# The second head group's scores as pairs of 32-row fp32 matmuls, a reordered last chain and new orders on four engines

## What was changed

- The second group (q1, k1) gets no low parts and no stack. ScalarE copies q1 and k1 as fp32 into `wide`, and `scores_together` computes its scores as fp32 matmuls of 32 rows each, two at a time on neighbouring row groups and into two banks. Its 12 scores a batch become 6 such pairs; the first group's 12 stay as they are, and the stack DMAs carry one group instead of two. q1's and k1's banks are freed by ScalarE.
- Before the first batch the features come as q0, k0, q1, k1, and VectorE's first normalisation comes ahead of the low parts.
- After the last batch the orders on TensorE and VectorE change, with the counts of `keep_busy`. `final` waits for each group's gate by itself. The last batch's reduction is written token-major by swapping the operands, and VectorE reduces it from PSUM tile by tile, in place of ScalarE's copy, the matmul with `sums`, and one step of the digit split. The batch before it is packed into a score bank.
- The lists of the steady step are reordered on all four engines.

```diff
@@ -55,31 +55,32 @@
 TENSOR = """
-    score score sum score q1 q0 attend score gate0 score score k0 score final gate1 score score v1 k1 score score v2
-    attend red0 score score red1 score red2 zT score score attend logit score score red3 score v0 score attend score
-    score red4 tokT score red5 score attend attend
+    score score q0 score sum attend score score gate0 score final score q1 score k0 score score attend attend k1 score
+    score score v1 v2 score gate1 zT score score score red0 attend score logit red1 v0 red2 red3 tokT score score score
+    score attend score red4 red5 score attend
     """.split()
 SCALAR = """
-    exp sum exp q1 q0 exp exp gate0 k0 exp exp exp square gate1 exp v1 k1 exp v2 exp exp exp exp exp zT exp exp exp exp
-    sign exp exp v0 exp tokT exp exp packed exp
+    exp q0 exp sum exp exp gate0 exp exp exp exp square exp q1 k0 exp exp k1 exp v1 v2 exp gate1 exp exp zT exp exp exp
+    v0 exp sign exp tokT exp exp exp exp packed
     """.split()
 VECTOR = """
-    max max max inverse max max prod0 q1 q0 gate_old max inverse max max k0 max final prod1 variance prod2 max inverse
-    k1 max max max max max max max prod3 inverse max index inverse max max prod4 max prod5 inverse gate_new max max max
+    max max max inverse max max q0 gate_old max max max inverse final max prod0 inverse variance max max k0 max max
+    prod1 max max inverse max prod2 max prod3 max inverse index max max prod4 gate_new prod5 max inverse max max max
     """.split()
 GPSIMD = """
-    next1 values output values next2 norm values next3 values next4 gather0 values gather1 values gather2
+    values next1 output values values norm next2 values next3 gather0 values gather1 values next4 gather2
     """.split()
 FEATURES = ("q0", "q1", "k0", "k1")
-TENSOR_HEAD = [n for n in TENSOR if n in FEATURES] + "v0 v1 v2 gate0 gate1 score score tokT".split()
-SCALAR_HEAD = [n for n in SCALAR if n in FEATURES] + "v0 v1 v2 gate0 gate1 tokT".split()
-VECTOR_HEAD = [n for n in VECTOR if n in FEATURES]
+QK_HEAD = ["q0", "k0", "q1", "k1"]
+TENSOR_HEAD = QK_HEAD + "v0 v1 v2 gate0 gate1 score score tokT".split()
+SCALAR_HEAD = QK_HEAD + "v0 v1 v2 gate0 gate1 tokT".split()
+VECTOR_HEAD = ["q0", "k0"]
 GPSIMD_HEAD = []
-TENSOR_TAIL = "sum attend final red0 zT logit red1 red2 red3 red4 red5".split()
+TENSOR_TAIL = "sum attend red0 final red1 red2 zT logit red3 red4 red5".split()
 SCALAR_TAIL = "sum square sign zT packed".split()
-VECTOR_TAIL = "inverse gate_old final variance prod0 norm prod1 prod2 index prod3 prod4 prod5".split()
+VECTOR_TAIL = "inverse prod0 prod1 gate_old prod2 final variance norm prod3 prod4 index prod5".split()
 GPSIMD_TAIL = "values gather_old output norm gather0 gather1 gather2".split()
-BUSY_TAIL = {"final": 3, "red0": 5, "zT": 3, "logit": 2, "red1": 2, "red2": 1, "red3": 1, "red4": 1, "red5": 1}
+BUSY_TAIL = {"final": 1, "red0": 1, "zT": 8, "logit": 1, "red3": 1, "red4": 1, "red5": 1}
 BUSY_LAST = {"red0": 14, "red1": 1, "red2": 6, "red3": 1, "red4": 2, "red5": 1, "sum": 2}
@@ -91,13 +92,14 @@
 STAGE.update({f"prod{i}": "X" for i in range(PARTS_X)})
-FREED_BY_ACT = {"tokT", "sum", "gate0", "gate1", "zT", "v0", "v1", "v2", "red0"}
+FREED_BY_ACT = {"q1", "k1", "tokT", "sum", "gate0", "gate1", "zT", "v0", "v1", "v2", "red0"}
 FREED_AS = {"packed": "red0", "index": "logit"}
...
 WARM = 4
-QK = [n for n in SCALAR if n in ("q0", "q1", "k0", "k1")]
-LOWS = [n for n in VECTOR if n in ("q0", "q1", "k0", "k1")]
+QK = [n for n in SCALAR if n in ("q0", "k0")]
+LOWS = [n for n in VECTOR if n in ("q0", "k0")]
+TOGETHER, OFFSET = 2, 1
 QK_FIRST = 0 if LOWS[0][0] == "q" else 1
@@ -117,7 +119,7 @@
         for s in range(-2, STEPS):
-            now = lambda n: n in USES and STAGE[n] in stages(s) and not (n == "red0" and s > B)
+            now = lambda n: n in USES and STAGE[n] in stages(s) and not (n == "red0" and s >= B)
             for name in SCALAR_TAIL if s >= B else SCALAR_HEAD if s == -1 else SCALAR:
@@ -237,8 +239,9 @@
         znT = sb("znT", [128, 2, N], F16)
-        qk = sb("qk", [128, 4, HG, N], F16)
-        stack = [sb(f"stack{i}", [128, 2, 4, HG, N], F16) for i in range(2)]
+        qk = sb("qk", [128, 4, N], F16)
+        stack = [sb(f"stack{i}", [128, 2, 4, N], F16) for i in range(2)]
+        wide = [sb(f"wide{i}", [128, 2, N]) for i in range(2)]
         vv = [sb(f"vv{i}", [TP, TT, INNER]) for i in range(2)]
@@ -320,8 +323,11 @@
-            bank = work[:, ring.bank("red0"), :] if s <= B else scores[:, 1 + t, :]
+            bank = work[:, ring.bank("red0"), :] if s < B else scores[:, SB - 1, :]
             return bank[:, TP * t:TP * t + TP]
+        def last_tile(t):
+            return scores[0:TP, 1 + t, 0:128]
@@ -349,8 +355,7 @@
             part = 2 * i + (r % 2 if i else r // 2)
-            eng.dma_start(dst[r:128:4, i].rearrange("p h g n -> p h (g n)"),
-                          qk[:, part].rearrange("p g n -> p (g n)")).then_inc(stacked, 16)
+            eng.dma_start(dst[r:128:4, i], qk[:, part]).then_inc(stacked, 16)
@@ -429,10 +434,8 @@
                     geq(sp, stacked, 128 * b)
-                    for i, last in ((QK_FIRST, max(LOWS[:3], key=lambda n: (n[0] == LOWS[0][0]) * (LOWS.index(n) + 1))), (1 - QK_FIRST, LOWS[3])):
+                    for i, last in ((QK_FIRST, LOWS[0]), (1 - QK_FIRST, LOWS[1])):
                         sp.wait_ge(work_dve, ring.freed(last))
@@ -561,12 +564,12 @@
                 def final():
-                    pe.wait_ge(gated, 2 * (s - 1) + 2)
                     o = open_bank("final")
...
                               skip_group_check=True)
-                    for t in range(TT):
-                        for g in range(HG):
+                    for g in range(HG):
+                        pe.wait_ge(gated, 2 * (s - 1) + g + 1)
+                        for t in range(TT):
                             mm = pe.matmul(o[0:TP, (C + 1) * t:(C + 1) * (t + 1)], att[:, g, TP * t:TP * t + TP], wfh[:, g, :],
@@ -580,10 +583,10 @@
                 def logit():
-                    pe.wait_ge(work_act, ring.freed("zT"))
                     o = open_bank("logit")
...
                               skip_group_check=True)
+                    pe.wait_ge(work_act, ring.freed("zT"))
                     for t in range(TT):
@@ -594,21 +597,28 @@
                     pe.wait_ge(prod_ready, PARTS_X * (s - 2) + i + 1)
-                    if i == 0 and s <= B:
+                    if i == 0 and s < B:
                         open_bank("red0")
                     for k in range(8 * u, 8 * u + 8):
-                        mm = pe.matmul(pack(s, t, ring), entry[0:TP, t, 128 * k:128 * k + 128], ident[0:TP, 0:TP],
-                                       start=(k == 0), stop=(k == 15), skip_group_check=True)
+                        part = entry[0:TP, t, 128 * k:128 * k + 128]
+                        if s <= B:
+                            mm = pe.matmul(pack(s, t, ring), part, ident[0:TP, 0:TP], start=(k == 0), stop=(k == 15),
+                                           skip_group_check=True)
+                        else:
+                            mm = pe.matmul(last_tile(t), ident[0:TP, 0:TP], part, start=(k == 0), stop=(k == 15),
+                                           skip_group_check=True)
                     if u == 1:
...
                 def total():
-                    if s < B + 2:
+                    if s == B + 2:
+                        return
+                    if s == B + 1:
+                        pe.wait_ge(pack_copied, 1)
+                    else:
                         pe.wait_ge(work_act, ring.freed_before("red0"))
...
                     for t in range(TT):
-                        if s == B + 2:
-                            pe.wait_ge(pack_copied, t + 1)
                         mm = pe.matmul(o[0:TP, PAIRS * t:PAIRS * t + PAIRS], pk[:, TP * t:TP * t + TP], sums[:],
@@ -632,12 +642,27 @@
+                def scores_together(b, k):
+                    if k == 4 * TT:
+                        pe.wait_ge(work_act, max(all_banks.frees[b - 1, "q1"], all_banks.frees[b - 1, "k1"]))
+                    geq(pe, exp_done, 24 * b + k + TOGETHER - SB)
+                    t = k // 4 % TT
+                    for n in range(k, k + TOGETHER):
+                        rows = slice(D * (n % 4), D * (n % 4) + D)
+                        pe.matmul(scores[0:TP, (24 * b + n) % SB, 0:N], wide[b % 2][rows, 0, TP * t:TP * t + TP],
+                                  wide[b % 2][rows, 1, :], start=True, stop=True).then_inc(scored, 1)
...
-                    hg, t, i = k // 4 // TT, k // 4 % TT, k % 4
+                    t, i = k // 4, k % 4
+                    if k >= 4 * TT:
+                        if k % TOGETHER == OFFSET:
+                            scores_together(b, k - OFFSET)
+                        return
                     geq(pe, exp_done, 24 * b + k + 1 - SB)
```

(70 more changed lines are left out.)

## The computation

```python
# attention, x is (B=16, N=375, C=64), H=8 heads of D=32
normed = layernorm(x) * ln_gamma + ln_beta
q, k, v = split(normed @ W_qkv.T, 3)          # to heads: (B, H, N, 32)
gate = sigmoid(to_heads(x @ W_gate.T + b_gate))
scores = einsum('bhid,bhjd->bhij', q, k) * D ** (-0.5)
attn = softmax(scores, axis=-1)
out = einsum('bhij,bhid->bhjd', attn, v) * gate
h = h + x + out @ W_final.T + b_final
# experts: 64 inputs, 64 outputs, 8 experts
g = (sigmoid(z @ proj_w.T + proj_b) > 0.5)
w = einsum('be,eio->bio', g, weight)
y = einsum('bi,bio->bo', sign(z), sign(w)) * scale   # z = layernorm(h)
h = h + y
```

## Where the time went without the edit

| | |
|---|---|
| time, median of 3 runs | 388.62 us |
| profiled execution | 388.46 us, span 386.7 us |
| PE busy | 359.2 us (93%) |
| DVE busy | 345.3 us (89%) |
| ACT busy | 326.9 us (85%) |
| POOL busy | 272.5 us (70%) |
| chain that ended last, by engine | PE 55%, DVE 23%, ACT 12%, issue 3% |
| DMA | 54.73 MB, mean 142 GB/s; queue q1 28.90 MB, of which the stacks are 128 issues |

### One profiled run, no edit

One profiled execution on the slowest core, in us unless ns is written; L12 is line 12 of the kernel. 1 busy time (PEld: TensorE's weight loads), 2 busy tenths in 40 slices (PEclk: granted clock), 3 DMA queues, 4 the chain that ended last, 5 costly groups with the idle time before them and its releaser, 6 DMA issues.

```text
span 386.7 us, 9471 instructions
## 1 busy us (share of the span) xinstructions
PE 359.2 (93%) x3136; PEld 214.2 (55%) x3136; DVE 345.3 (89%) x874; ACT 326.9 (85%) x1046; POOL 272.5 (70%) x430
## 2 busy tenths in 40 slices
PE   7999587988999999999999999999999999989795
PEld 3445243544666666666666656565656565644363
DVE  6685898979999999999999999999999999999444
ACT  2656388998999999999999999999999999988200
POOL 5556494677787878788787878787878575766560
PEclk9999988999999999999999999999999999999999
DMA  7200424227254545454645464545454545442341
GB/s 142 44 1 0 161 80 188 81 84 229 104 181 154 183 154 186 151 181 150 193 152 184 148 195 147 188 150 188 150 185 150 189 148 190 152 136 72 105 136 49
DMA packets 29867, 54.73 MB, mean 142 GB/s; under 512 B 4361, under 2 KB 23129, under 8 KB 29818
## 3 DMA queue, kind: packets, MB, share of 16 engines
q1 hardware_dynamic: 22826, 28.90, 22.3%
q0 software_dynamic: 6912, 25.17, 19.7%
q10 hardware_dynamic: 80, 0.05, 0.1%
HBM read 26.95 MB, written 2.58 MB: 76 GB/s over the span
## 4 chain that ended last, share of the span: by engine, by line
PE 55%; DVE 23%; ACT 12%; issue 3%; SPq 2%; DMA 2%; POOL 1%; POOLq 0%
PE attend L622 13%; PE scores L640 11%; DVE mx L1023 10%; PE work L600 9%; ACT probs L795 8%; DVE qk L937 4%; DVE entry L963 3%; PE work L457 2%; PE scores L463 2%; PE scores L486 2%; DVE att L1014 2%; PE work L558 2%; ACT gate L737 2%; PE work L589 2%; PE work L549 1%
## 5 line engine op out<-in xcount | busy, mean ns | idle before, releaser
L795 ACT ACTIVATE probs<-scores,mx 125x375 f32<-125x375 f32 x384 | 220.3, 602 | 4.2 <-DVE mx L1023 3.7
L1023 DVE TENSOR_REDUCE mx<-scores 125x1 f32<-125x375 f32 x384 | 187.9, 534 | 3.3 <-PE scores L640 2.0
L640 PE MATMUL scores<-stack 128*125 128x375 f16 x384 | 110.6, 341 | 8.8 <-ACT probs L795 5.0
L795 ACT ACTIVATION_READ_ACCUMULATOR probs<-scores,mx 125x1 f32 x384 | 90.7, 236 | 0.0
L622 PE MATMUL attend<-probs,vn 125*32 125x375 f32 x768 | 78.0, 492 | 0.2 <-POOL vn L1112 0.2
L640 PEld LDWEIGHTS scores<-stack 128*125 128x125 f16 x384 | 48.5, 137 | 52.6 <-ACT probs L795 31.6
L963 DVE TENSOR_TENSOR entry<-entry,sgn 125x1024 f16<-125x1024 f16 x96 | 65.5, 688 | 5.8 <-DMA entry<-sign_table,idx 5.8
L1139 POOL DMA_INDIRECT entry<-sign_table,idx x48 | 56.3, 1172 | 16.1 <-DVE idx L972 6.4
L1112 POOL TENSOR_TENSOR vn<-vv,ri 125x128 f32<-125x128 f32 x96 | 39.4, 411 | 28.3 <-DVE ri L1009 27.5
L600 PE MATMUL work<-ident,entry 125*128 125x125 f16 x720 | 54.6, 218 | 1.3 <-DVE entry L963 1.3
L600 PEld LDWEIGHTS work<-ident,entry 125*128 125x128 f16 x720 | 46.2, 98 | 16.2 <-issue 7.9
(11 more groups left out here) (156 smaller groups left out, 598.1 us busy)
## 6 DMA issues: line engine op xcount, KB each, us to landing
stack<-qk SPq DMA_DIRECT2D x128, 187.5 KB
out<-yo SPq DMA_DIRECT2D x16, 93.8 KB
sign_table<-table SPq DMA_DIRECT2D x1, 1024.0 KB, 4.2
entry<-sign_table,idx POOLq DMA_INDIRECT x48, 5.4
w<-in_w_in SPq DMA_DIRECT2D x2, 256.0 KB, 6.9
cw<-in_conv_w SPq DMA_DIRECT2D x1, 384.0 KB, 4.6
ow<-in_out_w SPq DMA_DIRECT2D x1, 260.0 KB
bits<-in_c_bits SPq DMA_DIRECT2D x1, 128.0 KB
```

Of the source, the lines that this page charges most:

```text
L640: pe.matmul(scores[0:TP, (24 * b + k) % SB, 0:N], slots[:, 0, i, hg, TP * t:TP * t + TP], slots[:, 1, i, hg, :], start=True, stop=True).th ...
L795: act.activation(probs[:, g % SLOTS, i, :], scores[0:TP, (24 * s + k) % SB, 0:N], ACT.Exp, scale=-1.0, bias=mx[:, g % SLOTS, i:i + 1], acc ...
L1023: dve.tensor_reduce(mx[:, k // 4 % SLOTS, k % 4:k % 4 + 1], scores[0:TP, (24 * s + k) % SB, 0:N], AX.X, ALU.min).then_inc(max_ready, 1)
```

## Timing with the edit

Change in run time: +6.1%.

The changed kernel takes 414.73 us (median of four runs, 412.09 to 423.52) against 388.55 us (388.47 to 392.56): a ratio of 1.061, with a 95% interval of 1.054 to 1.068. It is slower by 6%; this ratio leaves out the slowest of the four executions, without which the median is 412.18 us. The one left out is the profiled one, 423.52 us: its granted TensorE clock stood at 0.50 from 60 to 76 us and again from 386 to 392. The steady stage is read from 200 us on, where the clock is 1.00, and the fastest execution, 412.09 us, is the one to set against 388.47.

The account below looks back on a forecast made before the run. ScalarE, VectorE and TensorE were all taken as full in a 19.25 us batch. About -1 us over 16 steady batches, -1 at the start and -2.5 at the end gave -4.5: 384 us, range 376 to 395.

Parts of the forecast that it names:

- TensorE's load before: Steady stage: about 17 us of a 19.25 us batch without waits and overlapped ends, so 18.8 to 20 after.
- A pair's price: Steady scores on TensorE: a 375-column fp32 pair takes 0.62 to 0.82 us, six pairs 3.7 to 4.9.
- VectorE's relief: Steady stage: two low parts fewer free some 0.95 us a batch; ScalarE's floor caps the gain at 0.3 to 0.6.
- The new orders: Steady lists on all four engines: the prediction gave their reordering no term.
- The start: Before the first batch: stacks carry half the bytes and wait for two low parts, not four; about 1 us gained.
- The end: After the last batch: short reductions replace the sum and a dependent step, other work is reordered; about 2.5 us gained.
- The strongest way to the other side: Steady stage: pairs cost 0.82 us, issue late, TensorE binds at 20 us; near 396 us; slower by over 1%: 0.25.

## Looking back

### Why the prediction was wrong

The forecast was 384 us with a range of 376 to 395; the kernel took 414.73 us, and 412.09 in its fastest execution against 388.47 before, 6% longer. The main cause is TensorE's time for the fp32 pairs, 0.83 us a pair against 0.32 for the two fp16 scores it replaces, on an engine that had no slack where those scores lie. With the steady lists of the kernel before, fp16 pairs gave a period (the time of one batch in the steady stage) of 19.44 us and fp32 pairs 22.48: precision alone is 3.04 us a batch, about 49 us over 16. Four runs, each cell a period and a median time:

| us | fp16 pairs | fp32 pairs |
|---|---|---|
| steady lists of the kernel before | 19.44, 393.17 | 22.48, 434.45 |
| new steady lists (fp32: the changed kernel) | 19.92, 398.83 | 21.08, 414.73 |

From the kernel before the period goes from 19.25 to 19.44 us with fp16 pairs and two low parts fewer, to 22.48 by precision, and back to 21.08 by the new lists. The chain that ended last, in one steady period of the kernel before:

```profile
212.31 0.47 ACT gate L737
212.78 0.04 issue
212.83 0.33 PE work L549
...
215.51 0.32 PE scores L640 x2
215.83 0.44 PE work L600 x8
...
224.64 0.32 PE scores L640
224.96 0.02 issue
224.98 0.55 DVE mx L1023
```

- **TensorE's load before: wrong, and this step failed.** The prediction put it at 17 us of a 19.25 us period "without waits and overlapped ends", which left 2 us of slack to absorb the pairs; and though its own load after, 18.8 to 20 us, passed the period at the top, it took 0.05 us off the period. The engine's records had filled 18.95 us, and in the period from 206.45 us the chain before ran over TensorE without a gap from 212.83 to 224.96, the stretch in which the second group's scores are issued; whatever slack there was lay outside it. Putting 3.0 us of matmuls beside those scores in the kernel before, nothing else changed, gave 22.16 us a batch and 428.19 us: 2.91 of the 3.0 came through. A load averaged over the period said nothing of that. It was also too low as an average. In the changed kernel with one entry of GpSimd's list moved, the chain of a period is nothing but TensorE, 20.55 us; less the 4.0 us of its pairs and plus 1.9 for twelve fp16 scores that is 18.4 us, an estimate, of which some 0.4 is what pairs add to the matmuls behind them. So the load before was about 18 us, not 17. One part of it: four fp32 `attend` matmuls take 0.77 us in the chain when they stand alone and 1.40 for two such groups in a row, where 0.62 a group is an estimate of their streaming from the rate of the table's fp32 matmuls (0.84 us for 512 columns).
- **A pair's price: slightly too low.** The prediction read 0.62 to 0.82 us out of 512-column fp32 pairs in the table's chunks (0.62 + 0.42 us); the pairs took 0.83. The upper end was the right reading, since about 0.2 us comes anew with each pair that stands alone; two pairs in a row took 0.84 together. One more piece was at nothing: the matmul behind a pair takes longer too. A reduction of eight records takes 0.44 us behind an fp16 score in the kernel before and 0.55 behind a pair. The Trainium skill, "TensorE: Matmul & The Clock Gate", in the section "Why this matters for your kernels", says that a matmul of 32 rows takes as long as one of 128 rows and that the gain lies in concurrency alone. On the concurrency the trace agrees: two fp32 scores on two row groups took 0.83 us and four on four row groups 0.84. No run here has a 128-row fp32 score to compare.
- **VectorE's relief: too high.** The prediction capped the gain from the two low parts that VectorE loses at 0.3 to 0.6 us a batch, where it took ScalarE to bind next. With the second group's low parts cut to one column in the kernel before, the period went from 19.25 to 19.18 us. TensorE was next: its share of the chain went from 55% to 70%, ScalarE's only from 12% to 14%.
- **The new orders: not costed.** The prediction gave the reordered steady lists no term. They cut the pairs' damage from 22.48 to 21.08 us a batch. At one place they put two pairs behind one another, and the two together take 0.84 us, the price of one. But they also let GpSimd's values wait behind its gather, and TensorE for the values: moving that one list entry took the changed kernel from 21.08 to 20.55 us a batch, and to 408.46 us. With fp16 pairs TensorE waits 0.98 us at this place, and the period is 19.92 us, where fp16 pairs in the old lists have 19.44; how much of that is this wait is not shown.
- **The start: wrong sign.** Half the bytes did shorten the landing, from 2.92 to 2.02 us. But the change puts VectorE's normalisation ahead of the low parts, which start at 40.86 us in the chain in place of 38.55, and the first score starts at 49.23 us, not 48.04. The prediction took 1 us off, for half the bytes and for waiting on two low parts instead of four; 1.2 us came on. The two low parts that went had cost nothing here: they ended at 41.40 us, while SyncE was issuing the stacks' eight DMAs one by one, from 39.62 us on, which took 6.1 us before and 6.4 after.
- **The end: the size right, its parts not tested.** The prediction took 2.5 us off for the sum that goes and for the reordering. From the last exponential to the end of the span it was 28.4 us before and 26.1 after (25.6 in the run with the moved list entry). Of that, 0.7 us lies behind the last reduction (5.4 us before, 4.7 after), where the matmul with `sums` went; the rest lies before it, and no run takes the reordered steps apart.
- **The strongest way to the other side: the mechanism right, its size too small.** The prediction named, as its way to a slower kernel, TensorE binding at 20 us a batch and 396 us. TensorE bound at 20.55 us of work, with 0.53 of waiting on top.

The sum: the stretch from the first score to the last exponential took 310.3 us before. In the fastest execution after, with a span of 410.3 us and the start and end of the profiled one, it is 334.9. That is 24.6 us more, with 1.2 more at the start and 2.2 less at the end, of the 23.6 between the spans of 386.7 and 410.3; the stretch is what is left of the span, so this sum closes by itself and tests nothing. The 1.83 us of a steady batch would be 29 over 16. That the first batches grow less is seen in the run with the moved entry: from the first score to the first copy of `psums` it took 64.1 us, 62.2 before, 1.9 more, where 1.3 a batch would be 4.2. Whether that is because less other work stands beside them, or because the clock of the kernel before was itself at 0.60 from 48 to 52 us, stays open.

### What to carry to other kernels

When work moves to an engine, read its slack in the stretch of the chain where the work will lie, not over the whole period: an engine that records 98% busy and carries the chain there without a gap has almost none, and what is added arrives nearly in full. Before an engine is relieved, find what would bind next; here the records of three engines lay within 0.14 us of one another. And after a reorder, follow one turn of the chain through every engine: an entry that waits for another engine holds up everything queued behind it, and that cost can grow when the fuller engine gets lighter.

### What the runs showed that was not expected

- Two pairs issued one after the other, on four different row groups, ran together: eight records in 0.84 us, as long as the four records of one pair, 0.83. Four heads at once cost what two did. It happened at one place of the new orders, and needs four free score banks of five.
- A pair that stands alone pays about 0.2 us over its streaming, 0.62 in fp32 by the table's rate, and 0.14 over the 0.16 of a 375-column fp16 score.
- The clock was less steady in the first batches and near the end. In the profiled execution after it was 0.50, the 1.2 GHz level, from 60 to 76 us, after TensorE had been busy 6.8 of the 11 us from 49 to 60. With only GpSimd's list entry moved, TensorE was as idle there, 6.8 of 11 us, and the clock stayed at 1.00. What decides between them stays open. Near the end it was at 0.50 again, from 386 to 392 us of that execution, and so it was in the run with the moved entry from 370 to 375 us and in the one with fp16 pairs in the old lists from 360 to 365; the kernel before and the one with fp32 pairs in the old lists kept 1.00 there. Executions of the changed kernel at a mean clock of 0.996 took 412.1 us, one at 0.958 took 423.5.

The busy time of each engine in two stretches of the kernel after; the clock is the third number from the end:

```profile
56.00:60.00 4.00, 2.02 (x14) 0.49 (x17) 4.00 (x9) 2.97 (x11) 1.47 (x4) 0.88 0.29 90
60.00:64.00 4.00, 4.00 (x18) 1.39 (x11) 2.29 (x5) 1.57 (x5) 1.24 (x1) 0.50 0.18 59
```

And in the same stretches of the run with the moved entry:

```profile
56.00:60.00 4.00, 2.02 (x19) 0.45 (x17) 4.00 (x9) 2.97 (x11) 1.43 (x4) 1.00 0.30 93
60.00:64.00 4.00, 4.00 (x25) 1.84 (x23) 3.41 (x8) 3.07 (x11) 1.28 (x1) 1.00 0.18 55
```
